# A ternary feed-forward ahead of selective scans, with decays, weight quantizing and the next norm made beside other stages

## The chip, the cores and the metric

One core of one Trainium2 chip runs the kernel in one launch. The metric is the device time in microseconds; the median of the runs is compared. The engines are TensorE (PE), VectorE (DVE), ScalarE (ACT), GpSimd (POOL) and SyncE (SP, which here only issues transfers). Each runs its own list of instructions in order and waits on semaphores.

## The reference

Four layers work on x of 2 x 1024 tokens of 256 numbers. Each normalises x and adds two results to it, an attention-like part and a feed-forward, both of the same normalised xn:

```python
xn = _layernorm(x, axis=-1)
x = x + _L2_attn_ref(xn, ...) + _L2_ffn_ref(xn, L2_ffn_w1, L2_ffn_w2, L2_ffn_w3)
```

The third layer matters here. Its first part is a selective scan (Mamba form): a projection gives z, x, B, C and dt; x, B and C pass a convolution over four tokens and silu; `dt = softplus(dt + dt_bias)`, the decay is `a = exp(dt * -exp(A_log))`, the state follows `s = a * s + dt * x * B` along the tokens for 32 heads, and `y = C s + D x` is gated, normalised by groups and projected out, with a bias `b_out`. Its second part is a ternary feed-forward:

```python
q = lambda w: jnp.clip(jnp.round(w / (jnp.mean(jnp.abs(w)) + 1e-8)), -1, 1)
hidden = jax.nn.sigmoid(x @ q(w1).T) * (x @ q(w2).T)      # 704 columns
out = hidden @ q(w3).T
```

Since both parts read the same xn and are added to x, either may be computed first. The fourth layer (attention and 16 experts with a router) starts from the norm of that x.

## The kernel before

Everything lies in SBUF: `X` (16 row groups of 128 tokens), `XNT` (the normalised input, transposed, 2 x 2048 columns) and the weights of the layer at work. `stages()` (L2693) gives a list of stages; every engine walks through all of them in that order. Inside a stage engines meet by counting semaphores; a `Barrier` ends it on all four compute engines. SP follows the same list and only waits where a stage's `sp` says so.

The stages around the change, with the line numbers of the profile:

- `Ffn`, the feed-forward of layer 2. A *step* makes 128 hidden columns for 512 tokens (a tile): two gate and two up matmuls (L368, L373), silu on ScalarE (L395), the product on VectorE (L408). Two PSUM banks each for gate and up let TensorE run two steps ahead. A tile has eight steps; the down products of a tile (L384) and the norm of its rows stand between steps of the next one. The norm (`Norm`) takes statistics per row group (L287, L290), a root by `pow` on POOL (L311), scaled rows on VectorE (L305), transposes on TensorE (L269) and a copy into `XNT` on ScalarE (L280).
- `MambaBias` adds `b_out` to the 16 row groups of X on POOL (L1379). `MambaSteps` makes the decays: 32 matmuls of 32 columns for dt (64 instructions, L1407), a chain on VectorE for softplus (a polynomial after one exponential, L1438 to L1471, each operation on 128 x 512 and waiting for the one before), one more exponential, 16 transposes (L1415), copies to rows (L1474), 16 short scans (L1478), a split into two rounded halves (L1430, L1489), and the scaling of the output weights by the norm weights on VectorE (L1484).
- `MambaScan`, 32 steps of 512 tokens for four heads. Each engine's order comes from the table `AT`: a kind of work at step n stands at time n plus a number, and `order()` sorts by that time. Transfers for `Crep` are issued by SP (L1947). At its end SP loads the ternary weights w1 and w2 (L1954).
- `Quantize`: loads w3 (L2015), means of absolute values for three blocks of weights (VectorE L1993, summed over partitions by a matmul with ones L1978), thresholds, then comparison and difference (L2003, L2005). ScalarE and POOL split XNT into a rounded high half and the rest (L1985, L2012).
- `Ternary`: like `Ffn` with six steps to a tile, eight rounded matmuls a step (L2058, L2063: high and low half of the input). ScalarE takes the sigmoid (L2092) and rounds VectorE's product (L2106) to a high half (L2095); POOL subtracts to get the low half (L2131). Both halves go into the down products (L2076), whose result VectorE adds to X (L2117). Three buffers hold products; ScalarE's order is sigmoid n, high half n:

```python
            e.activation(self.tmp[n % 3][:r, :], self.net.PS[:r, n % 2, :], ACT.Sigmoid).then_inc(self.s.sem, 1)
            w.wait_ge(self.m, n + 1)
            w.wait_ge(self.d, 2 * (tt - 1))
            e.activation(self.H[tt % 2][:r, 0, f, :], self.prod[n % 3][:r, :], ACT.Copy).then_inc(self.hi.sem, 1)
```

  The norm of layer 4 stands between its steps and behind its last tile, as in `Ffn`.
- Behind its barrier SP loads 14 of 16 experts' weights (`LoadExperts`, L2173), POOL adds a bias (L2188), and `Router` and `Attend3` begin (L2232).

## Time and profile before

| | us |
|---|---|
| median of 3 runs (lowest, highest) | 2967.41 (2967.40, 2970.79) |
| the profiled execution, its own time | 2965.47 |
| its span | 2963.70 |
| TensorE busy, share of the span | 2740.9, 92% |
| VectorE | 1660.4, 56% |
| ScalarE | 1061.1, 36% |
| GpSimd | 927.2, 31% |
| mean granted TensorE clock | 0.959 |

The 40 slices of the page give a tenth of busy time per engine in 74 us; the third layer's second half lies in slices 22 to 36. A matmul in fp32 shows as two instructions, one with rounded operands as one. Ends of matmuls are modelled, so a busy TensorE isn't TensorE at its peak, but a gap in front of one is a wait. A granted clock of 1.00 is 2.4 GHz, 0.50 is 1.2 GHz. Times in the views count from the start of the span.

### The profile page before, as it was taken

To read this page: it belongs to the slowest core of one execution; us is meant where nothing else is said; L and a number is where in the kernel's file an instruction comes from. 1 tells how busy PE (TensorE), PEld (TensorE's weight loads), DVE (VectorE), ACT (ScalarE), POOL (GpSimd) and SP (SyncE) were. 2 spreads that over 40 slices of the span, in tenths; PEclk is the share of its full clock that TensorE was granted. 3 is DMA by queue.
4 is the path that set the end of the run, shared out by engine and by line. 5 is a ranking of instruction groups with operands and counts; after the bars stand their busy time and mean duration, and the time that the engine had idled before them with its cause. 6 is when DMAs were issued, how large, how long until landed. Compare 5 with 4: busy or idle time off the path is not lost. (4 is left out here: it accounts for less than half of the span.)

```text
span 2963.7 us, 35157 instructions
## 1 busy us (share of the span) xinstructions
PE 2740.9 (92%) x13440; PEld 1709.2 (58%) x13440; DVE 1660.4 (56%) x3223; ACT 1061.1 (36%) x1937; POOL 927.2 (31%) x905
## 2 busy tenths in 40 slices
PE   5899989999999999999999993999999996969997
PEld 3555554665556555556555662566666664746665
DVE  4665672225575574665661227888878884433224
ACT  1445453113444443544442102343434433312222
POOL 3221210002232232232220011566666666442004
PEclk9999999998999999999999996999999998969998
DMA  4133121003000000000001000000000001061223
GB/s 129 28 51 59 24 49 57 0 25 116 1 1 1 1 1 0 1 1 1 15 1 69 1 29 5 18 13 14 15 15 12 15 12 34 7 250 58 66 65 100
DMA packets 53366, 100.64 MB, mean 34 GB/s; under 512 B 10128, under 2 KB 34832, under 8 KB 52048
## 3 DMA queue, kind: packets, MB, share of 16 engines
q1 hardware_dynamic: 49608, 88.94, 10.7%
q0 software_dynamic: 3072, 8.39, 0.9%
q10 hardware_dynamic: 520, 1.07, 0.3%
q8 instruction: 107, 1.75, 0.2%
q14 instruction: 59, 0.48, 0.1%
HBM read 54.32 MB, written 18.61 MB: 25 GB/s over the span
## 5 line engine op out<-in xcount | busy, mean ns | idle before, releaser
L1154 PE MATMUL ps<-back 128*128 128x512 f32 x576 | 292.0, 596 | 0.3 <-ACT back L1195 0.3
L1195 ACT ACTIVATE back<-ps 128x512 f32<-128x512 f32 x288 | 170.1, 597 | 266.0 <-PE ps L1145 264.4
L825 DVE TENSOR_REDUCE front<-ps 128x1 f32<-128x512 f32 (+3 forms) x384 | 195.6, 552 | 99.7 <-PE ps L679 76.9
L1190 ACT ACTIVATE back<-ps,front 128x128 f32<-128x128 f32 (+7 forms) x256 | 189.1, 739 | 77.0 <-DVE front L1235 74.9
L1145 PEld LDWEIGHTS ps<-front,back 128*128 128x128 f32 x1152 | 140.8, 141 | 118.5 <-issue 94.8
L1278 POOL TENSOR_TENSOR back<-back 128x512 f32<-128x512 f32 x72 | 91.4, 1270 | 359.7 <-DVE back L1223 359.6
L1288 POOL TENSOR_SCALAR back<-back,front 128x128 f32<-128x128 f32 (+5 forms) x192 | 142.6, 746 | 191.3 <-DVE front L1254 188.5
L1235 DVE TENSOR_REDUCE front<-ps 128x1 f32<-128x128 f32 (+7 forms) x256 | 194.0, 758 | 8.8
L784 ACT ACTIVATE back<-ps 128x1024 f32<-128x1024 f32 (+1 forms) x192 | 151.8, 811 | 129.5 <-PE ps L701 128.7
L1822 DVE TENSOR_TENSOR_SCAN back<-ps,back 128x512 f32<-128x512 f32 x128 | 155.7, 1217 | 47.4 <-PE ps L1646 47.4
L1145 PE MATMUL ps<-front,back 128*128 128x128 f32 x1152 | 170.5, 273 | 3.6 <-DVE back L1260 3.6
L1228 DVE TENSOR_TENSOR ps<-ps,front 128x128 f32<-128x128 f32 x256 | 76.0, 297 | 166.1 <-PE ps L1136 166.1
L1633 PE MATMUL ps<-front 128*128 128x512 f32 x320 | 147.8, 606 | 13.9 <-DVEq L174 12.9
L676 PE MATMUL ps<-rounded 128*128 128x512 f32 (+3 forms) x384 | 144.8, 413 | 16.4 <-DMA rounded<-rounded 12.2
L1126 PE MATMUL ps<-front 128*128 128x512 f32 x320 | 151.2, 597 | 0.0
L1136 PE MATMUL ps<-front,back 128*128 128x512 f32 (+3 forms) x384 | 145.8, 491 | 4.0 <-POOL back L1278 4.0
L1136 PE MATMUL ps<-back 128*128 128x512 f32 (+3 forms) x384 | 145.0, 486 | 0.0
L896 POOL TENSOR_SCALAR_AFFINE_SELECT back<-back 128x256 f32<-128x256 f32 x128 | 51.8, 408 | 294.1 <-ACT back L784 294.0
L408 DVE TENSOR_TENSOR back<-back,ps 128x512 f32<-128x512 f32 x64 | 44.0, 687 | 164.4 <-PE ps L373 156.1
L395 ACT ACTIVATE back<-ps 128x512 f32<-128x512 f32 x64 | 38.2, 597 | 255.8 <-PE ps L368 255.8
L311 POOL TENSOR_TENSOR back<-back,front 128x4 f32<-128x4 f32 x8 | 8.1, 1014 | 388.0 <-DVE back L293 388.0
L1674 PE MATMUL ps<-front 128*128 128x512 f32 x256 | 127.0, 618 | 0.0
(308 smaller groups left out, 5764.5 us busy)
## 6 DMA issues: line engine op xcount, KB each, us to landing
whole<-l_w SPq DMA_DIRECT2D x32, 512.0 KB, 14.5
front<-back SPq DMA_DIRECT2D x128, 64.0 KB, 2.0
rounded<-rounded SPq DMA_DIRECT2D x120, 64.0 KB
rounded<-front SPq DMA_DIRECT2D x120, 64.0 KB
xg<-front SPq DMA_DIRECT2D x1, 6016.0 KB, 31.7
front<-xg SPq DMA_DIRECT2D x47, 128.0 KB, 2.2
yg<-front SPq DMA_DIRECT2D x47, 128.0 KB, 1.7
front<-l_win SPq DMA_DIRECT2D x1, 4640.0 KB, 13.4
```

The source lines that it names most:

```text
L676: t = e.matmul(o[:, 0:n], self.QS[:, s, h, qt], self.KS[:, s, h, 512 * r:512 * r + n], start=True, stop=not last, skip_group_check=True)
L784: e.activation(self.PT[j % 2][:, 2 * a:2 * a + 2, c:512], PS[:, 2 * a:2 * a + 2, c:512], ACT.Exp).then_inc(A.sem, 1)
L825: e.tensor_reduce(self.nm[u % 2][:, r, t, h:h + 1], self.bank(step)[:, 0:n], AX.X, ALU.max, negate=True).then_inc(D.sem, 1)
L1126: t = e.matmul(o, W, XNT[:, k, tok], start=(k == 0), stop=(k == 1))
L1136: t = e.matmul(s[:, c:c + m], self.Q[:, h, qt * 128:qt * 128 + 128], self.Kt[G % 2][:, c:c + m], start=True, stop=True)
L1145: t = e.transpose(p[:, h * 128:h * 128 + 128], self.P[n % 2][:, h, j * 128:j * 128 + 128], net.ident)
L1154: e.matmul(PS[:, 7, :], self.V[:, j, G % 4 * 128:G % 4 * 128 + 128], self.turned(("turn", n, j)), start=(j == 0), stop=(j == qt)).then_inc ...
L1190: e.activation(self.P[n % 2][:, h, :nk], s[:, :nk], ACT.Exp, bias=st[:, 0, h:h + 1], scale=1.0, accum_out=st[:, 1, h:h + 1]).then_inc(A.se ...
L1195: e.activation(self.turned(step), self.bank(step), ACT.Copy).then_inc(A.sem, 1)
L1235: e.tensor_reduce(self.st[n % 2][:, 0, h:h + 1], s[:, :nk], AX.X, ALU.max, negate=True).then_inc(D.sem, 1)
L1633: t = e.matmul(p, m.Win[:, k, col:col + 128], XNT[:, k, tok], start=(k == 0), stop=(k == 1))
L1822: e.tensor_tensor_scan(m.LT[:, h, four, :].rearrange("p a b -> p (a b)"), self.bank(step, self.B), m.ident4, 0.0, ALU.mult, ALU.add).then_ ...
```

## The change

The ternary feed-forward moves ahead of the scans, and three bodies of work move into stages with other work:

- *Quantizing* is no stage any more. Its loads (w1 and w2 in one transfer, w3 in another) are issued ahead of those of layer 3's weights, at the start of layer 2's feed-forward. `Quantize.dve_piece` is called behind each product of that stage: reductions at steps 3, 4, 5, thresholds at 7, comparison and difference of a block at 8, 16 and 24; TensorE sums over partitions behind step 6, all three blocks in one small matmul.
- *The decays* are no stage any more. TensorE makes the dt products ahead of the first ternary step, VectorE the first four operations (`dve_begin`); the rest is cut up behind the products of steps 1 to 22 (`dve_piece`), exponentials behind the sigmoids of steps 0 and 11 (`act_piece`), transposes behind steps 13 to 16. The chain has 15 operations where it had 24, since additions and multiplications are fused; the reciprocal is cut in two. ScalarE scales the output weights (steps 10 to 17) instead of VectorE. The bias `b_out` is added by POOL, two row groups behind each low half of steps 0 to 7.
- *The ternary stage* splits its input tile by tile (`split`), two tiles ahead, keeps the halves of nine products, and ScalarE rounds product n-1 behind sigmoid n. It has no norm.
- *The norm of layer 4* is given places in the scans' order (`NORM`): statistics of groups 0 and 1 at 17 and 18, of 2 and 3 at 32.6 and 33.6; rows and transposes behind the last gate product (`wait_read`).
- *Layer 4's loads* are issued ahead of the barrier: the small ones behind the last product of the scans, the 14 experts' behind the last result of the scans on the three other engines. The memset of the first columns of `RAW` moves to the start of the scans.

```diff
@@ class Load
+        self.net, self.pairs, self.after = net, pairs, []
     def sp(self, e, w):
+        for signal, n in self.after:
+            w.wait_ge(signal, n)
         for dst, src in self.pairs:
             e.dma_start(dst, self.net.ins[src]).then_inc(self.arrived.sem, 16)
...
@@ class Ffn
...
+                if self.side:
+                    self.side.pe_piece(e, w, n)
+                if self.side:
+                    self.side.dve_piece(e, w, n)
...
@@ class MambaSteps (MambaBias is gone)
+    def pe_begin(self, e, w):
         net, m = self.net, self.m
+        p = net.PS[:, 6, :]
         w.wait_ge(m.load.arrived, m.load.total)
         for i in range(NT):
             for k in range(2):
                 t = e.matmul(p[:, i * 32:i * 32 + 32], net.XNT[:, k, i * 128:i * 128 + 128], m.Win[:, k, 4608:4640],
                              start=(k == 0), stop=(k == 1))
         t.then_inc(self.mm.sem, 1)
+    def pe_piece(self, e, w, n):
+        net, j = self.net, n - 13
+        if 0 <= j < 4:
+            w.wait_ge(self.a, 1)
+            w.wait_ge(self.lin, 1)
             w.wait_ge(self.r, j - 1)
             for i in range(4):
+                t = e.transpose(net.PS[0:32, 6 + j % 2, i * 128:i * 128 + 128], self.W[1][:, j * 4 + i, :], net.ident)
             t.then_inc(self.turned.sem, 1)
+    def act_piece(self, e, w, n):
+        m, W = self.m, self.W
+        if n == 0:
+            w.wait_ge(self.lin, 4)
+            e.activation(W[2], W[1], ACT.Exp).then_inc(self.exp.sem, 1)
+            e.activation(m.dv[:, 3, :], m.dv[:, 3, :], ACT.Exp).then_inc(self.exp.sem, 1)
+        elif n == 11:
+            w.wait_ge(self.a_in, 1)
+            e.activation(W[1], W[1], ACT.Exp, scale=-1.0).then_inc(self.a.sem, 1)
...
+        if 10 <= n < 18:
+            w.wait_ge(m.late.arrived, 16)
+            for k in (2 * n - 20, 2 * n - 19):
+                e.activation(m.Wout[:, k, :], m.Wout[:, k, :], ACT.Copy, scale=m.nw[:, k:k + 1])
+    def dve_begin(self, e, w):
+        net, m, W, c = self.net, self.m, self.W, self.lin
         wide = lambda r: m.dv[:, r:r + 1, :].broadcast_to([128, 16, 32])
+        w.wait_ge(m.load.arrived, m.load.total)
+        e.tensor_tensor(m.bm, m.bin, m.mup, ALU.mult)
         w.wait_ge(self.mm, 1)
+        e.tensor_tensor(W[0], net.PS[:, 6, :].rearrange("p (a b) -> p a b", a=16), wide(0), ALU.add).then_inc(c.sem, 1)
         w.wait_ge(c, 1)
+        e.tensor_tensor(W[0], W[0], wide(1), ALU.mult).then_inc(c.sem, 1)
         w.wait_ge(c, 2)
+        e.tensor_tensor(W[0], W[0], wide(2), ALU.add).then_inc(c.sem, 1)
         w.wait_ge(c, 3)
+        e.scalar_tensor_tensor(W[1], W[0], -1.0, W[0], ALU.mult, ALU.min).then_inc(c.sem, 1)
+    def dve_piece(self, e, w, n):
+        net, m, W, R, c = self.net, self.m, self.W, self.rows, self.chain
+        wide = lambda r: m.dv[:, r:r + 1, :].broadcast_to([128, 16, 32])
+        if n == 1:
+            w.wait_ge(self.exp, 1)
+            e.tensor_scalar(W[3], W[2], 2.0, None, ALU.add).then_inc(c.sem, 1)
+            w.wait_ge(c, 1)
+            e.reciprocal(W[3][:, 0:8, :], W[3][:, 0:8, :]).then_inc(c.sem, 1)
+        elif n == 2:
+            e.reciprocal(W[3][:, 8:16, :], W[3][:, 8:16, :]).then_inc(c.sem, 1)
+        elif n == 3:
+            w.wait_ge(c, 3)
+            e.tensor_tensor(W[3], W[2], W[3], ALU.mult).then_inc(c.sem, 1)
+            w.wait_ge(c, 4)
+            e.tensor_tensor(W[4], W[3], W[3], ALU.mult).then_inc(c.sem, 1)
+        elif n == 4:
+            w.wait_ge(c, 5)
+            e.tensor_scalar(W[5], W[4], 2.0 / 17.0, None, ALU.mult).then_inc(c.sem, 1)
+        elif 5 <= n < 10:
+            for i in ((0,), (1, 2), (3, 4), (5, 6), (7,))[n - 5]:
+                k = (15, 13, 11, 9, 7, 5, 3, 1)[i]
+                w.wait_ge(c, 6 + i)
+                e.scalar_tensor_tensor(W[5], W[5], 2.0 / k, W[4] if k > 1 else W[3], ALU.add,
+                                       ALU.mult).then_inc(c.sem, 1)
+        elif n == 10:
+            w.wait_ge(c, 14)
+            e.scalar_tensor_tensor(m.dt, W[0], 0.0, W[5], ALU.max, ALU.add).then_inc(c.sem, 1)
+            w.wait_ge(c, 15)
+            w.wait_ge(self.exp, 2)
+            e.tensor_tensor(W[1], m.dt, wide(3), ALU.mult).then_inc(self.a_in.sem, 1)
+        elif 14 <= n < 18:
+            j = n - 14
             w.wait_ge(self.turned, j + 1)
+            e.tensor_copy(R[0:32, j * 512:j * 512 + 512], net.PS[0:32, 6 + j % 2, :]).then_inc(self.r.sem, 1)
+            w.wait_ge(self.r, j + 1)
+            for i in range(4 * j, 4 * j + 4):
+                o = slice(i * 128, i * 128 + 128)
+                e.tensor_tensor_scan(R[32:64, o], R[0:32, o], net.ones[0:32, :], 1.0, ALU.mult,
+                                     ALU.mult).then_inc(self.prod.sem, 1)
+        elif n == 18:
+            w.wait_ge(self.prod, 16)
+            e.memset(R[0:32, 0:2048:128], 0.0).then_inc(self.prod.sem, 1)
...
+    def pool_begin(self, e, w):
         m, ident = self.m, self.net.ident
         e.memset(m.mhalf, -0.5)
         e.tensor_tensor(m.pair, ident[:, 0:64], ident[:, 64:128], ALU.add)
+        for i in range(4):
+            e.tensor_copy(m.ident4[:, i * 128:i * 128 + 128], ident)
...
@@ class MambaScan
+    NORM = {"pe": {"turn": (32.5, 32.6, 33.3, 34.2)}, "act": {"xnt": (32.6, 32.7, 33.4, 34.3)},
+            "dve": {"stats": (17.0, 18.0, 32.6, 33.6), "rows": (32.0, 32.1, 33.2, 34.0)},
+            "pool": {"root": (17.5, 18.5, 32.7, 33.7)}}
+    def __init__(self, net, mem, norm, clear):
...
+        beside = [k for kinds in self.NORM.values() for k in kinds]
+        self.pn, self.an, self.dn, self.gn = [{s: i + 1 for i, s in enumerate(s for s in o if s[0] not in beside)}
+                                              for o in (p, a, d, g)]
+        for kind, places in self.NORM[engine].items():
+            for r, t in enumerate(places):
+                add(t, kind, r)
+    def wait_read(self, w):
+        for s in range(2):
+            w.wait_ge(self.products, self.pn["gate", self.N - 1, s])
+            elif kind == "turn":
+                w.wait_ge(self.results, self.dn["end", self.N - 1, 1])
+                w.wait_ge(self.results, self.dn["h", self.N - 1, 2])
+                self.norm.pe_turn(e, w, n)
+            elif kind == "xnt":
+                self.wait_read(w)
+                self.norm.act_out(e, w, n)
+            elif kind == "stats":
+                half = (14, 15, 30, 31)[n]
+                w.wait_ge(self.clear.done, 16)
+                w.wait_ge(self.pooled, self.gn["out", half, 0])
+                w.wait_ge(self.pooled, self.gn["out", half, 1])
+                self.norm.dve_stats(e, w, n)
+            elif kind == "rows":
+                self.wait_read(w)
+                self.norm.dve_rows(e, w, n)
+            elif kind == "root":
+                self.norm.pool_root(e, w, n)
...
@@ class Quantize
+        self.load = Load(net, "w_ffn3", [(W12, "l2_w12"), (self.W3, "l2_w3")])
+    def pe_piece(self, e, w, n):
+        if n == 6:
+            w.wait_ge(self.sum, 3)
+            e.matmul(self.net.PS[:, 6, 0:3], self.net.ones, self.st[:, 0:3], start=True, stop=True).then_inc(self.all.sem, 1)
+    def dve_piece(self, e, w, n):
+        st = self.st
+        if n in (3, 4, 5):
+            w.wait_ge(self.load.arrived, 32)
+            e.tensor_reduce(st[:, n - 3:n - 2], self.all3[n - 3][0], AX.XY, ALU.add,
                             apply_absolute_value=True).then_inc(self.sum.sem, 1)
+        elif n == 7:
...
+        elif n in (8, 16, 24):
+            k = n // 8 - 1
...
+            w.wait_ge(self.thr, 2)
+            w.wait_ge(self.high, k)
+            e.tensor_scalar(tm, W, st[:, 9 + k:10 + k], None, ALU.is_lt).then_inc(self.low.sem, 1)
+            w.wait_ge(self.low, k + 1)
+            e.scalar_tensor_tensor(Q, W, st[:, 6 + k:7 + k], tm, ALU.is_gt, ALU.subtract).then_inc(self.high.sem, 1)
...
@@ class Ternary
+        order = self.order = Order()
+        order.add("split", 0)
+        order.add("split", 1)
         for tt in range(5):
             for f in range(6 if tt < 4 else 0):
+                order.add("up", tt, f)
+                if f == 3 and tt:
+                    order.add("down", tt - 1, 0)
+                if f == 4 and tt:
+                    order.add("down", tt - 1, 2)
+                if f == 2 and 0 < tt < 3:
+                    order.add("split", tt + 1)
+        order.add("down", 3, 0)
+        order.add("down", 3, 2)
...
+        self.steps.pe_begin(e, w)
+                w.wait_ge(self.first, tt + 1)
+                w.wait_ge(self.rest, tt + 1)
+                self.steps.pe_piece(e, w, n)
...
+    def high(self, e, w, n):
+        r = self.rows(n % 6)
+        w.wait_ge(self.m_, n + 1)
+        w.wait_ge(self.d, 2 * ((n - 9) // 6 + 1))
+        e.activation(self.H[n % 9][:r, 0, :], self.prod[n % 3][:r, :], ACT.Copy).then_inc(self.hi.sem, 1)
     def act(self, e, w):
...
+            elif step[0] == "up":
+                _, tt, f = step
+                r = self.rows(f)
+                w.wait_ge(self.g, n + 1)
+                w.wait_ge(self.m_, n - 2)
+                e.activation(self.tmp[n % 3][:r, :], self.net.PS[:r, n % 2, :], ACT.Sigmoid).then_inc(self.s.sem, 1)
+                if n:
+                    self.high(e, w, n - 1)
+                self.steps.act_piece(e, w, n)
+        self.high(e, w, 23)
...
+                w.wait_ge(self.hi, n - 2)
+                self.steps.dve_piece(e, w, n)
...
+            if step[0] == "split":
+                XP = self.XP[n % 2]
+                w.wait_ge(self.first, n + 1)
+                w.wait_ge(self.u, 6 * (n - 1))
+                e.tensor_tensor(XP[:, 1], net.XNT[:, :, n * 512:n * 512 + 512], XP[:, 0],
+                                ALU.subtract).then_inc(self.rest.sem, 1)
+                if n == 1:
+                    self.steps.pool_begin(e, w)
+                    w.wait_ge(self.m.load.arrived, self.m.load.total)
+            elif step[0] == "up":
+                r = self.rows(step[2])
+                w.wait_ge(self.hi, n + 1)
+                w.wait_ge(self.d, 2 * ((n - 9) // 6 + 1))
+                e.tensor_tensor(self.H[n % 9][:r, 1, :], self.prod[n % 3][:r, :], self.H[n % 9][:r, 0, :],
+                                ALU.subtract).then_inc(self.lo.sem, 1)
+                for i in range(2 * n, min(2 * n + 2, NT)):
+                    e.tensor_tensor(net.X[:, i, :], net.X[:, i, :], self.m.bout, ALU.add).then_inc(self.biased.sem, 1)
...
@@ def stages
     m = Mamba(net)
-    out += [m.load, Ffn(net, Wgu, Wd, f, Norm(net, work=beside, inside=True)), Barrier(net)]
-    out += [m.late, MambaBias(net, m), MambaSteps(net, m), Barrier(net)]
-    scan = MambaScan(net, m)
-    q = Quantize(net, m, scan)
-    out += [scan, Barrier(net), q, Barrier(net)]
-    m = Memory3(net)
+    q = Quantize(net)
+    out += [q.load, m.load, Ffn(net, Wgu, Wd, f, Norm(net, work=beside, inside=True), side=q), Barrier(net)]
+    out += [m.late, Ternary(net, m, q, MambaSteps(net, m)), Barrier(net)]
+    last = Memory3(net)
+    scan = MambaScan(net, m, Norm(net, last.XN, CONST0 + 784, inside=True), clear)
+    m = last
     weights = LoadExperts(net, 0, 14)
-    out += [m.load, Ternary(net, q, Norm(net, m.XN, m.AW, inside=True), m.MW), Barrier(net)]
+    m.load.after = [(scan.products, len(scan.pn))]
+    weights.after = [(scan.activations, len(scan.an)), (scan.results, len(scan.dn)), (scan.pooled, len(scan.gn))]
+    out += [scan, m.load, weights, Barrier(net)]
     bias = Bias3(net, m)
-    out += [weights, bias]
+    out += [bias]
     router = Router(net, m, clear)
     late = LoadExperts(net, 14, 16, weights.arrived)
-    late.after = (router.qk, 4)
+    late.after = [(router.qk, 4)]
     x = Experts(net, m, router, weights)
     first = [(b, qt) for qt in range(6) for b in range(2)]
-    last = [(b, qt) for qt in (6, 7) for b in range(2)]
+    rest = [(b, qt) for qt in (6, 7) for b in range(2)]
     out += [router, late, Attend3(net, m, router, bias, first), Barrier(net), x, Stored(net, x), Barrier(net),
-            Attend3(net, m, router, bias, last, True)]
+            Attend3(net, m, router, bias, rest, True)]
     return out
```

## Rows read from the trace of the kernel before

**Rows 1.** Windows: stretch and length in us, busy us (instructions), TensorE's granted clock, DMA.

```profile
1768.40:1821.60 53.20, 17.56 (x80) 15.62 (x80) 33.87 (x70) 4.85 (x8) 12.31 (x23) 0.53 0.11 40
1821.60:2499.00 677.40, 660.75 (x4864) 418.54 (x4864) 537.99 (x616) 274.36 (x449) 421.82 (x280) 0.98 0.06 16
2499.00:2521.60 22.60, 1.73 (x6) 1.50 (x6) 15.68 (x18) 4.27 (x8) 11.86 (x8) 0.56 0.10 35
2521.60:2616.70 95.10, 83.06 (x416) 65.50 (x416) 37.37 (x84) 32.61 (x53) 34.95 (x28) 0.93 0.02 6
```

**Rows 2.** Timeline, TensorE, decay stage: start us, us, engine, line, operation, shapes, count.

```profile
1768.47 13.86 PE L1407 MATMUL ps<-front 128*128 128x32 f32 x64 [1.15 <-ACTq L170]
...
1805.00 3.70 PE L1415 MATMUL ps<-front,back 128*32 128x128 f32 x16 [22.68 <-ACT back L1425]
```

**Rows 3.** Timeline, TensorE, ternary stage.

```profile
2521.60 2.07 PE L2058 MATMUL ps<-rounded 128*128 128x512 f32 x4 [3.44 <-DVEq L174]
...
2525.18 1.37 PE L2058 MATMUL ps<-rounded 128*128 128x512 f32 x4
...
2527.31 1.08 PE L2058 MATMUL ps<-rounded 128*128 128x512 f32 x4
...
2540.06 7.22 PE L2076 MATMUL ps<-rounded 128*128 128x256 f32 x48
...
2600.54 8.75 PE L2076 MATMUL ps<-rounded 128*128 128x256 f32 x48 [2.87 <-issue]
```

**Rows 4.** Timeline, VectorE, second feed-forward; in brackets the idle time before.

```profile
1606.04 0.69 DVE L408 TENSOR_TENSOR back<-back,ps 128x512 f32<-128x512 f32 x1 [2.75 <-PE ps L373]
```

**Rows 5.** Groups by line and form, decay stage: busy us, mean ns, idle before, releasers.

```profile
L1379 POOL TENSOR_TENSOR front<-front,back 128x256 f32<-128x256 f32 x16 | 11.0, 723 | 0.0
...
L1461 DVE TENSOR_TENSOR back<-back 128x512 f32<-128x512 f32 x7 | 4.8, 693 | 0.2
...
L1452 DVE RECIPROCAL back<-back 128x512 f32<-128x512 f32 x1 | 3.4, 3352 | 0.0
...
L1422 ACT ACT_TABLE_LOAD x1 | 1.3, 1283 | 17.4 <-DVE back L1447 17.4
```

**Rows 6.** Groups by line and form, ternary stage.

```profile
L2131 POOL TENSOR_TENSOR rounded<-front,rounded 128x512 fp32r<-128x512 f32 x20 | 25.8, 1289 | 32.1 <-ACT rounded L2095 32.1
```

**Rows 7.** Timeline of all engines, two places early in the scans.

```profile
1855.03 1.26 POOL L1913 TENSOR_TENSOR back<-back,front 128x512 f32<-128x512 f32 x1 [12.98 <-ACT front L1764]
1855.04 2.86 DVE L1857 TENSOR_TENSOR back<-back,front 128x1536 f32<-128x1536 f32 x1 [0.25 <-ACT front L1764]
...
1872.53 1.76 DVE L1857 TENSOR_TENSOR back<-back,front 128x1536 f32<-128x1536 f32 x1
...
1872.64 2.77 POOL L1913 TENSOR_TENSOR back<-back,front 128x512 f32<-128x512 f32 x1 [7.66 <-DVE back L1850]
```

**Rows 8.** Timeline of all engines, end of the ternary stage.

```profile
2610.05 1.40 DVE L287 BATCH_NORM_STATS2 front<-front 128x6 f32<-128x256 f32 x4
...
2612.02 1.01 POOL L311 TENSOR_TENSOR front<-front 128x4 f32<-128x4 f32 x1 [11.58 <-DVE front L293]
...
2615.60 1.02 ACT L280 ACTIVATE front<-ps 128x1024 f32<-128x1024 f32 x1 [15.59 <-PE ps L269]
```

**Rows 9.** Timeline of all engines, end of the scans.

```profile
2492.14 1.02 PE L1719 MATMUL ps<-front 128*128 128x2 f32 x8 [2.31 <-POOL front L1923]
...
2497.67 1.26 POOL L1935 TENSOR_TENSOR front<-front 128x512 f32<-128x512 f32 x1 [0.21 <-ACT front L1796]
```

**Rows 10.** Groups by line and form, quantizing stage.

```profile
L1993 DVE TENSOR_REDUCE front<-front 128x1 f32<-128x1408 f32 x2 | 3.2, 1612 | 15.8 <-ACTq L170 15.8
...
L2005 DVE SCALAR_TENSOR_TENSOR rounded<-front 128x1408 fp32r<-128x1408 f32 x2 | 4.2, 2123 | 0.1
```

**Rows 11.** DMA issues: tiles, queue, count, KB each, median us from issue to landing.

```profile
front<-l_w SPq DMA_DIRECT2D x1, 1408.0 KB, 6.2
```

**Rows 12.** Timeline, TensorE, start of the scans.

```profile
1821.62 12.75 PE L1633 MATMUL ps<-front 128*128 128x512 f32 x24 [12.92 <-DVEq L174]
```

More of the change, by code:

```diff
@@ L2014, in sp @@
[L2014 to L2026 removed]
+            w.wait_ge(self.gam, 1)
```

293 lines of the change are left out of this document (75 added, 218 removed).

## The prediction

> **What bounds the kernel now.** I began with the page's 40 slices: TensorE is nearly always busy and its clock nearly always at the upper level, except in a few slices. Then I cut the third layer into its stages [rows 1]; the reader sees there which engine fills each. From 1768.4 to 1821.6 us (bias and decays) TensorE works 17.6 of 53.2 us at a granted clock of 0.53, while VectorE works through one dependent chain. From 2499.0 to 2521.6 (quantizing) TensorE has 1.7 us of work. In the scans and in the ternary feed-forward TensorE is busy 661 of 677 and 83 of 95 us. So two stretches, 53.2 + 22.6 us, have TensorE waiting on work of VectorE that needs no result of a scan, and the stretch 2499.0 to 2616.7 (117.7 us) lies behind the scans.
>
> **What goes.** The decay stage, 53.2 us, and all between scan end and expert stage, 117.7 us: 170.9 us.
>
> **What comes, 1: the ternary stage in its new place.** It opens with the 64 small matmuls for dt, 13.9 us at the clock of that stretch [rows 2]; the first split of the input runs beside them. Then, from the ternary stage as it runs now [rows 3]: seven steps of eight matmuls lie between 2527.31 and 2540.06, 1.82 us each, so 24 steps are 43.7; the first step took 3.58 and the second 2.13 at the rising clock, together 2.1 more; three pairs of down products at 7.2 and the last at 8.75 make 30.3; before the last one TensorE waits 2.9 for the halves of the last product. The 16 transposes of the decays go between steps, 3.70 us at the low clock [rows 2], so 1.9 at the upper one. The last add, 0.69 by its form [rows 4], and the barrier are 0.8. Sum: 13.9 + 43.7 + 2.1 + 30.3 + 2.9 + 1.9 + 0.8 = 95.6 us if nothing added is felt.
>
> It will be felt. A step lasts only 1.82 us, and VectorE already has one multiply of 0.69 in it (from PSUM). Its pieces come on top: two halves of the reciprocal (3.35 in all), some 14 operations of 0.69 in the chain's form [rows 5] and, at steps 14 to 17, copies and four short scans, about 2 us a step. POOL subtracts for 1.29 per step [rows 6] and now also adds the bias to two row groups, 2 x 0.69 (11.0 us by 16) [rows 5], so steps 0 to 7 cost POOL 2.67 each. Queued behind these: VectorE's product n waits for POOL's low half n-3 (three buffers), and TensorE's step n+2 waits for product n. POOL can't start before ScalarE has done sigmoid 0, two exponentials, sigmoid 1 and the first high half: with three table loads of 1.28 [rows 5], four passes of 0.6 and 2.1 for the first products at the low clock, 8.6 us after the dt products, near 1791 us. And POOL and VectorE don't overlap freely when both read two SBUF operands [rows 7]: in the first pair POOL came first (1.26), and VectorE's operation behind it took 2.86; in the second VectorE came first (1.76), and POOL took 2.77 instead.
>
> Step 10 of TensorE needs low half 5. POOL's work to there is 5 x 2.67 + 1.29 = 14.6, VectorE's two-operand pieces to step 7 some 6; in turn they end at 1791 + 20.6 = 1811.6. TensorE without a stall would be there at 1782.4 + 2.1 + 10 x 1.82 = 1802.7. That is 8.9 us; a little of it overlaps, so I take 8. In the third tile ScalarE gets the third exponential with its table changes and the scaling of the output weights, and VectorE the short scans: I take 2 more, since the down products (7.2) give slack there. Bounds: below 0 (all in the idle time that VectorE and POOL have now); above 22: all two-operand work up to step 11 in turn (POOL 12 x 1.29 + 16 x 0.69 + 2.6 for a split, VectorE about 9, 38 us from 1791, against 1813.5 unstalled) gives 16, and 6 in the third tile. Value 10, stage 105.6.
>
> **What comes, 2: the norm behind the scans.** Its first half (statistics of groups 0 and 1) goes into VectorE's order in mid-scan. There TensorE fills the stretch and VectorE has 677 - 538 = 139 us idle [rows 1], so 2 x 2.0 us (2612.02 - 2610.05 [rows 8]) cost nothing; without that cover, 4 us. The rows and transposes of all four groups fall behind the last gate product. Now the scan ends with a variance product, two output products and POOL's last add at 2497.67 + 1.26 [rows 9]. Transposes of groups 0 and 1 are put between the variance and the outputs, and the second waits until ScalarE has copied the first: 0.9 + 1.0 + 0.9 and two hand-overs, 3.0 us later for all that follows. Then the last group's statistics, root, rows, transposes and copy take 2616.62 - 2610.05 = 6.6 us, as they do now at the end of the ternary stage [rows 8]. Together 9.6; bounds 6.6 (the first transposes lie in TensorE's present wait of 2.31 for POOL's square) and 12 (transposes at the low clock, 1.94 for a group).
>
> **What comes, 3: small ones.** Beside the second feed-forward VectorE waits 2.75 us of each step of 3.44 for TensorE [rows 4]. A reduction of 1.6 us fits there, and so does a comparison with its difference (2.12 us [rows 10]), at worst with one step's overrun, for which two PSUM buffers exist. The weights come with two transfers ahead of the layer's others; 1408 KB took 6.2 us to land [rows 11], and the first reader stands behind the product of rows 4, four steps of 3.44 into the stage. One more small matmul: +0.5 (0 to 2). The scan stage now starts after dense matmuls instead of an idle stretch. Its first 24 took 12.75 us [rows 12] where the steps of rows 4 (eight such in 3.44) give 10.3, and VectorE's first tap waits for two of them: -2 (0 to -3). The expert weights are issued some 7 us ahead of the barrier instead of behind it. On SP they pass only that barrier; behind them stand a load that waits for router products and loads that wait for the scatter: 0.
>
> **Sum** against the profiled execution: 2965.5 - 170.9 + 105.6 + 9.6 + 0.5 - 2.0 = 2908.3. The runs shown have a median 1.9 above that execution, so 2910.
>
> **Rivals.**
> *Everything is covered.* The pieces fit into the idle time (2 us felt), and the transposes into the tail (6.6): 2965.5 - 170.9 + 97.6 + 6.6 - 1.5 + 1.9 = 2899. For it: VectorE is busy 37 and POOL 35 of 95 us there now. Against: these are averages, the load sits in the first 18 steps.
>
> *The pieces stand in turn with POOL throughout.* 22 us of stalls, the tail at 12, no gain at the scan's start: 2965.5 - 170.9 + 117.6 + 12 + 0.5 + 1.9 = 2927. For it: both pairs of rows 7 are fully one after the other. Against: half of VectorE's work reads PSUM or one operand, and the down products give slack of 7.2 us per tile. The Trainium skill, page "SBUF — State Buffer", section "Who interferes with whom", says the same as a rule: a VectorE instruction with two SBUF inputs and a POOL instruction that reads SBUF exclude each other for a whole instruction, and whoever starts first goes first. The trace agrees (2.77 against 1.26); by the rule alone, with no slack, the time is this rival's.
>
> *Slower: TensorE's clock stays low.* Place: the ternary stage behind its 13.9 us of small matmuls, at a clock that was 0.53 over that stretch [rows 1]. If TensorE, stalled by its neighbours, got the lower level (1.2 GHz) all through, its 43.7 + 30.3 + 1.9 us of dense work double, the stalls and the ramp vanish in them: stage 95.6 - 2.1 + 75.9 = 169.4, time 2965.5 - 170.9 + 169.4 + 9.6 + 0.5 + 1.9 = 2976. It decides from 69 of those 76 us on (170.9 - 9.6 - 0.5 = 160.8 are left for the stage, of which 93.5 are used). For it: the stretch ahead is idle and low. Against: the same stage starts at the same low level now, behind a stretch at 0.56 [rows 1], and was at full rate from the third step [rows 3].
>
> That the change doesn't do what it says can't be excluded for one part: if the chain of decays ended behind the last ternary step, TensorE would idle again at the end. Its last piece is at step 22 of 23, so that is in the bounds above.
>
> **How the numbers follow.** Forecast 0.52 (own range 2903 to 2919), everything covered 0.21, all in turn 0.23, low clock 0.04. The range runs from 2895 to 2930: both neighbours lie in it, the low clock and what I mis-sized beyond them don't. About 0.2% (6 us) is what measurement can tell from no change. Faster 0.95, within 0.2% 0.01, slower 0.04.
>
> **What would show it.** After the second feed-forward: 64 small matmuls near 14 us, then ups with no stretch without TensorE. Right: between steps 3 and 12 TensorE waits for VectorE's products, and these for POOL's subtraction, some 8 us in all; the stage lasts about 105 us. The scan stage about 677 + 8 us, followed by the expert stage's first matmul with nothing between. Scan steps in the middle of the stage keep their length. Wrong if the ternary stage is under 98 or over 115 us, if the clock is low past its third step, if the scan's interior grows by over 5 us (VectorE's order is then the bound there), or if the second feed-forward grows by over 2 us (a load or a reduction is late). The stages ahead and the experts should be unchanged; a difference there of over 3 us would be one that I haven't foreseen.

## The result and the profile after

| | before | after |
|---|---|---|
| median of 8 runs each, us | 2967.41 (2963.28 to 2970.79) | 2913.53 (2906.26 to 2922.79) |
| ratio, 95% interval | | 0.9822 (0.9807 to 0.9837) |
| profiled execution, us (span) | 2965.47 (2963.70) | 2904.32 (2902.6) |

The forecast was 2910, in a range of 2895 to 2930. The profiled execution of the kernel after was faster than all eight of its runs: it is 61.1 us shorter in the span, the medians differ by 53.9.

Windows of the kernel after: second feed-forward, ternary stage, scans, router and experts. Columns as in [rows 1].

```profile
1589.28:1766.05 176.77, 170.44 (x546) 101.39 (x546) 53.04 (x105) 24.16 (x37) 4.05 (x4) 0.99 0.10 42
1766.05:1870.07 104.02, 94.14 (x465) 76.69 (x465) 62.40 (x78) 46.97 (x80) 58.45 (x50) 0.89 0.06 21
1870.07:2554.44 684.37, 662.26 (x4896) 421.09 (x4896) 552.48 (x668) 278.82 (x453) 428.68 (x285) 0.98 0.07 17
2554.44:2902.60 348.16, 308.26 (x1290) 211.92 (x1290) 116.78 (x309) 81.45 (x170) 74.19 (x85) 0.90 0.32 109
```

The decay stage, the quantizing and the ternary stage behind the scans [rows 1] are gone; one stage of 104.0 us has come, and the scans last 684.4 instead of 677.4.

TensorE in that stage, timeline: start us, us, engine, line, operation, shapes, count, in brackets the wait before and who ended it.

```profile
1766.05 13.86 PE L1392 MATMUL ps<-front 128*128 128x32 f32 x64 [1.15 <-ACTq L170]
1779.72 2.05 PE L2085 MATMUL ps<-rounded 128*128 128x512 f32 x4
...
1795.56 1.20 PE L2090 MATMUL ps<-rounded 128*128 128x512 f32 x4 [1.05 <-DVE back L2142]
...
1802.49 1.20 PE L2090 MATMUL ps<-rounded 128*128 128x512 f32 x4 [1.19 <-DVE back L2142]
1805.46 5.12 PE L2102 MATMUL ps<-rounded 128*128 128x256 f32 x24 [1.77 <-POOL rounded L2170]
...
1823.28 1.20 PE L2085 MATMUL ps<-rounded 128*128 128x512 f32 x4 [1.16 <-ACT back L2125]
...
1861.88 7.29 PE L2102 MATMUL ps<-rounded 128*128 128x256 f32 x48 [2.88 <-issue]
1870.07 10.57 PE L1647 MATMUL ps<-front 128*128 128x512 f32 x24 [0.90 <-DVEq L174]
```

The small matmuls for dt are those of [rows 2]. Between 1795 and 1806 stand the waits that were forecast (1.05, 1.19 and 1.77, 4.0 in all), the longest for POOL, and the down products behind it took 5.12 us instead of 3.6, at a granted clock of 0.66. All waits between steps add up to 6.1 us (two of 0.52 and 0.41 aren't shown), with the slow products to 7.6; the expectations below call these 7.6 the waits. The wait ahead of 1861.88 was there before, too [rows 3]. The first 24 matmuls of the scans took 10.57 us (12.75 in [rows 12]).

POOL and VectorE in the same stage:

```profile
1787.05 1.55 POOL L2170 TENSOR_TENSOR rounded<-back,rounded 128x512 fp32r<-128x512 f32 x1 [13.84 <-ACT rounded L2111]
1788.56 1.44 POOL L2173 TENSOR_TENSOR front<-front,back 128x256 f32<-128x256 f32 x2
...
1803.61 1.70 POOL L2170 TENSOR_TENSOR rounded<-back,rounded 64x512 fp32r<-64x512 f32 x1
...
1793.23 1.67 DVE L1454 TENSOR_TENSOR front<-front 128x512 f32<-128x512 f32 x1
...
1798.93 2.91 DVE L1462 SCALAR_TENSOR_TENSOR front<-front 128x512 f32<-128x512 f32 x2
...
1805.44 0.69 DVE L2142 TENSOR_TENSOR back<-back,ps 128x512 f32<-128x512 f32 x1 [1.25 <-POOL rounded L2170]
1806.05 4.26 DVE L1462 SCALAR_TENSOR_TENSOR front<-front 128x512 f32<-128x512 f32 x2
```

POOL starts its first low half at 1787.05 and ends the sixth at 1805.31. VectorE's pair of pieces, 0.69 each when alone [rows 5], took 4.26 at 1806.05. The first two of TensorE's waits end with products that followed directly on drawn-out pieces in VectorE's own queue (the 1.67 and the 2.91); only around the third wait did a product (1805.44) wait for POOL's low half, as the prediction had it for all.

End of the scans, TensorE and POOL, answering [rows 8] and [rows 9]:

```profile
2535.12 1.02 PE L1733 MATMUL ps<-front 128*128 128x2 f32 x8 [2.46 <-POOL front L1955]
2536.01 1.59 PE L271 MATMUL ps<-front 128*128 128x128 f32 x8
2538.71 1.97 PE L271 MATMUL ps<-front 128*128 128x128 f32 x8 [1.11 <-ACT front L282]
2540.47 4.98 PE L1743 MATMUL ps<-front,back 128*128 128x256 f32 x16
...
2546.41 1.26 POOL L1967 TENSOR_TENSOR front<-front 128x512 f32<-128x512 f32 x1 [0.46 <-ACT front L1814]
...
2554.44 5.73 PE L2273 MATMUL ps<-front 128*128 128x16 f32 x26 [1.15 <-ACTq L170]
```

From the last variance product (2535.12) to the first matmul of the router (2554.44) 19.3 us pass; from 2492.14 to the barrier at 2499.0 it was 6.9 [rows 9]. The output products took 4.98 us.

| term, us | forecast | measured in the profile after |
|---|---|---|
| removed | -170.9 | -170.9 |
| ternary stage | +105.6 | +104.0 |
| scans up to the last variance | -2.0 | -5.5 (670.5 to 665.05) |
| from there to the barrier | +9.6 | +12.5 |
| second feed-forward | +0.5 | +0.3 |
| stages ahead; router and experts | 0 | -2.6; +1.2 |
| sum | -57.2 | -61.0 |

### The profile page after: what moved, and what is told of

Same layout as the page of the kernel before. It is cut to its first block and busy times, and to the rows that moved or that the text cites. A ratio compares the mean times of both kernels' runs of the same rounds, so it can differ in the third digit from the quotient of the medians.

```text
span 2902.6 us, 35158 instructions
## 1 busy us (share of the span) xinstructions
PE 2732.8 (94%) x13436; PEld 1705.2 (59%) x13436; DVE 1663.7 (57%) x3193; ACT 1070.8 (37%) x1952; POOL 933.3 (32%) x901
## 3 DMA queue, kind: packets, MB, share of 16 engines
q10 hardware_dynamic: 520, 1.07, 0.3%
## 6 DMA issues: line engine op xcount, KB each, us to landing
front<-xg SPq DMA_DIRECT2D x47, 128.0 KB, 2.2
yg<-front SPq DMA_DIRECT2D x47, 128.0 KB, 1.7
```

## The experiments

Where nothing else is said, lengths are from one profile each; "into the stage" counts from the first dt matmul. The code ahead of the second feed-forward is the same in all these kernels, yet that stage began between 1587.9 and 1597.4 us in their profiles, so whole times of single runs tell little and stage lengths are compared.

### One part undone: the quantizing alone, the decays alone

Edit 1, a stage of its own that runs the same pieces:

```diff
-Ffn(net, Wgu, Wd, f, Norm(...), side=q), Barrier(net)
+Ffn(net, Wgu, Wd, f, Norm(...)), Barrier(net), QuantizeAlone(q), Barrier(net)
```

> One part of the change undone: the quantizing of the ternary weights is a stage of its own between the second feed-forward and the ternary one, with a barrier on either side. If the second feed-forward covered it, as predicted (cost 0.5 there), that stage keeps its length within 0.5 us and the new one adds its whole length: three reductions of 1.6, three pairs of comparison and difference of 2.1 each plus the larger third, small steps, one barrier, 15 us by the rows of before. Rival: it was only half covered, the feed-forward gets shorter by 5 or more and the sum grows by under 10.

Measured: the feed-forward lasted 176.5 us (176.8 with the pieces), the new stage 14.4, from VectorE's first reduction to the dt matmuls:

```profile
1773.96 4.80 DVE L2015 TENSOR_REDUCE front<-back 128x1 f32<-128x1408 f32 x3 [2.24 <-ACTq L170]
...
1788.38 1.92 PE L1392 MATMUL ps<-front 128*128 128x32 f32 x8 [8.90 <-DVEq L174]
```

The cover is worth 14.1 us and costs 0.3; the term +0.5 stands.

Edit 2, the same for dt, chain, bias and weight scaling:

```diff
-out += [m.late, Ternary(net, m, q, MambaSteps(net, m)), Barrier(net)]
+out += [m.late, StepsAlone(net, m, steps), Barrier(net), Ternary(net, m, q, steps), Barrier(net)]
```

> One part of the change undone: dt, the chain of decays, the bias and the scaling of the output weights stand as a stage of their own ahead of the ternary one, in the form that the kernel after has them. By the prediction's sum the ternary stage then loses dt (13.9), the waits (7.6) and the transposes (1.9) and lasts about 82, and the new stage some 48 (before it was 53.2 with a longer chain): 27 us more than together. Rival 1: the waits in the ternary stage come from its own halves, which POOL makes at 1.3 us a step; it stays at 88 or more and the sum is 33 more. Rival 2: VectorE's work runs so much faster alone that the stage lasts 40 and the covering was worth only 19.

Its windows, decay stage and ternary stage:

```profile
1774.07:1819.52 45.45, 17.74 (x80) 15.62 (x80) 26.19 (x46) 11.23 (x25) 12.25 (x22) 0.50 0.13 47
1819.52:1902.07 82.55, 75.17 (x384) 60.60 (x384) 22.00 (x32) 32.18 (x53) 40.25 (x28) 0.95 0.00 1
```

Together 128.0, 24.0 more than the merged stage; the pair of last down products took 7.29 in both, so the clock blurs this by no more than the slow products of step 10 (1.5). The ternary stage alone has no wait behind its first split but the one at its end, and lasts 82.6, as forecast. The size of the decay stage was missed by 2.5 (and the two lengths expected, 82 and 48, make 26 more than the merged stage, not 27). So of 45.4 us of decays 24.0 are covered and 21.4 stayed: dt is 13.9 of it, the waits with the slow products 7.6, the transposes 1.9 by their term; the other way go 3.7 us in which the ternary stage alone waits for its first split, which dt now covers; 1.7 are spread over the steps.

### What makes the waits: POOL's queue or VectorE's pieces

Edit 1: all bias additions at POOL's beginning.

```diff
+                    for i in range(NT):
+                        e.tensor_tensor(net.X[:, i, :], net.X[:, i, :], self.m.bout, ALU.add)...
-                for i in range(2 * n, min(2 * n + 2, NT)):
...
```

> POOL adds all 16 bias rows at its beginning, in the stretch of 13.8 us in which it stands idle (1773.2 to 1787.05 in the kernel after), instead of two behind each of its first eight low halves. In the kernel after the ternary stage lasts 104.0 us and TensorE's waits in it add up to 7.6. Theory (the prediction's): low halves come late because POOL's queue holds 16 x 0.69 us of additions between them, and VectorE's two-operand pieces are in its way; without the additions the waits at steps 6 to 11 (1.05, 1.19, 1.77, and the slow first down products, 1.5) go and the stage lasts about 99 us. Rival 1: VectorE's own pieces are too long for a step of 1.82 us whatever POOL does; the stage stays at 103 to 104. Rival 2: the additions collide with the four operations at VectorE's beginning and push the first product back; 104 or more.

Edit 2: the chain on one group of 16.

```diff
-e.reciprocal(W[3][:, 0:8, :], W[3][:, 0:8, :])
+e.reciprocal(W[3][:, 0:1, :], W[3][:, 0:1, :])
...
```

> Left out: the decay chain on VectorE (two reciprocals, two squares, eight fused multiply-adds) works on one of 16 groups only, with the same instructions and waits, so the decays are not those of the reference. The additions of the bias stay between POOL's low halves. If the stall needs both, POOL's longer queue and VectorE's pieces in its way, the stage falls from 104.0 to about 100, as with the bias moved. If POOL's queue alone makes it (2.67 us a step against 1.82), it stays at 103 to 104. If VectorE's pieces alone make it, it falls to about 98.

Both edits:

> Both edits together: bias at POOL's beginning, decay chain on one of 16 groups (decays not those of the reference). This is the stage with nothing added at steps 2 to 12: 104.0 - 7.6 of waits - 1.5 of slow down products + about 2 that stay at the last tiles = 97 us by the prediction's sum (its unstalled figure is 95.6). If the two edits add up, each by itself gives half of the 7; if they share one cause, each by itself gives nearly all of it. Rival: the waits come from the splitting into halves itself, and the stage stays over 101.

The last pair of down products takes 7.3 to 12.7 us by its clock (next section), so its start is compared. It came 95.8 us into the stage in the kernel after (95.1 in a second profile of it), 94.0 with the bias early, 95.2 with the small pieces, 92.2 with both. The length of the stage itself, 103.6, missed the expected 99; its waits fell from 6.1 to 4.7, and the down products at step 10 took 3.6. Two lines of the run with the bias early, POOL and VectorE:

```profile
1777.97 11.01 POOL L2167 TENSOR_TENSOR front<-front,back 128x256 f32<-128x256 f32 x16
...
1785.49 4.03 DVE L1433 TENSOR_TENSOR front<-front 128x512 f32<-128x512 f32 x1
```

Rival 2 is here: VectorE's second operation stands from 1785.49 until POOL's additions have ended (1788.98), and the first steps come later: two waits of 0.9 follow, and the matmuls behind them are slow (up to 1.91 instead of 1.07). In the run with the small pieces:

```profile
1804.25 1.27 POOL L2170 TENSOR_TENSOR rounded<-back,rounded 64x512 fp32r<-64x512 f32 x1
...
1810.75 1.39 POOL L2173 TENSOR_TENSOR front<-front,back 128x256 f32<-128x256 f32 x2
1813.53 1.28 POOL L2170 TENSOR_TENSOR rounded<-back,rounded 128x512 fp32r<-128x512 f32 x1 [1.39 <-ACT rounded L2111]
...
1803.64 8.55 DVE L1462 SCALAR_TENSOR_TENSOR front<-front 128x32 f32<-128x32 f32 x2
```

Two operations of 32 columns each lasted 8.55 us, until POOL's first gap (1812.14, after an unbroken queue since 1790.58). In that gap the next two took 0.41 together (1812.71). So a small piece can wait as long as a large one. POOL itself got faster: its first six low halves with their additions took 14.9 us there, near 5 x 2.67 + 1.29 = 14.6, and 18.3 in the kernel after; but the wait only moved to the next step (2.38 us for VectorE's product).

A place without that collision: the additions in the second feed-forward.

```diff
         for g in range(4):
             self.norm.pool_root(e, w, g)
+            w.wait_ge(self.norm.xn, 4 * g + 4)
+            for i in range(4 * g, 4 * g + 4):
+                e.tensor_tensor(net.X[:, i, :], net.X[:, i, :], self.bias.bout, ALU.add)
```

> All 16 bias additions go to POOL in the second feed-forward, four behind each group's normalized rows, where POOL is idle; the ternary stage has none. With the bias at POOL's beginning one of VectorE's first operations had lasted 4.03 us instead of 0.69 and the first steps came later. Theory: the queue on POOL is what the waits at steps 6 to 11 come from, and the collision at the beginning was the price of the first place; now the last down products start 92 to 93 us into the stage (95.8 in the kernel after, 94.0 with the bias early, 92.2 with the small pieces as well). Rival: VectorE's pieces keep the waits; 94 or more.

The last down products began 91.5 us into the stage, with VectorE's pieces at full size (92.2 with the small ones and the early bias). The feed-forward became 0.7 longer, as POOL is the last at its barrier. POOL now has gaps:

```profile
1793.72 2.73 POOL L2174 TENSOR_TENSOR rounded<-back,rounded 128x512 fp32r<-128x512 f32 x2 [13.84 <-ACT rounded L2117]
1798.37 1.30 POOL L2174 TENSOR_TENSOR rounded<-back,rounded 128x512 fp32r<-128x512 f32 x1 [1.93 <-ACT rounded L2117]
1800.58 1.74 POOL L2174 TENSOR_TENSOR rounded<-back,rounded 128x512 fp32r<-128x512 f32 x1 [0.91 <-ACT rounded L2117]
```

So the queue on POOL makes most of what is lost up to step 10: the last down products start 3.6 to 4.3 us earlier than in the two profiles of the kernel after, and where that has 4.0 us of waits two are left, 0.27 and 0.84, both for VectorE's product. What the pieces cost by themselves isn't shown exactly, as no run has small pieces together with the bias in the second feed-forward; with the bias early, small pieces brought the start from 94.0 to 92.2.

### TensorE's clock behind a short wait

The same 48 matmuls behind the same wait of 2.88 us (3.33 in one) took, in the ten profiles without an edit at that place, 7.29 twice, 8.76, 10.21, and between 11.53 and 12.68 six times. The granted clock was 1.00 in the profile of the kernel after (7.29) and 0.50 in one of the slow ones (both edits of the section above):

```profile
1861.07 12.68 PE L2102 MATMUL ps<-rounded 128*128 128x256 f32 x48 [2.87 <-issue]
1874.64 13.63 PE L1647 MATMUL ps<-front 128*128 128x512 f32 x24 [0.90 <-DVEq L174]
```

The edit puts unused matmuls into that wait:

```diff
             elif step[0] == "down":
+                if (tt, i) == (3, 0):
+                    w.wait_ge(self.steps.r, 4)
+                    for k in range(11):
+                        e.matmul(PS[:, 6 + k % 2, :], q.Q12[:, 0, 0:128], XP[:, k % 2, 0, :], start=True, stop=True)
```

> TensorE gets 11 matmuls of 512 columns (their results are not used) in the 2.9 us in which it waits for the last two halves of the ternary stage. In the five profiles so far the pair of down products behind that wait took 7.29, 8.76, 11.60, 12.66 and 12.68 us with the same instructions, and the granted clock was 1.0 there in the first and 0.5 to 0.7 in the others; in the slow ones the first matmuls of the scans were slow too. Theory: the wait lets the clock fall, in most runs, and that costs 0 to 12 us; with TensorE busy the pair takes 7.3 in every profile, the scans start at full clock, and the median falls by about 6 us against the kernel after (0.2%: to 0.980 of the kernel before). Rival: the clock falls there for another reason, as a matter of chance; the pair is again between 7.3 and 12.7 and the median stays at 0.982.

Of the five profiles that it names, the one at 8.76 had a clock of 0.80, not 0.5 to 0.7, and behind the 11.60 the first matmuls of the scans weren't slow (10.57).

```profile
1866.59 2.68 PE L2099 MATMUL ps<-rounded 128*128 128x512 f32 x11
1869.69 7.29 PE L2106 MATMUL ps<-rounded 128*128 128x256 f32 x48 [0.43 <-issue]
```

The pair took 7.29, and again 7.29 in both later profiles with this filling; without it that came twice in ten. The mean of the ten is 10.6, so some 3 us are to be had. In the time this isn't clear of noise: median 2909.25, ratio 0.9795 (0.9777 to 0.9812), whose interval overlaps that of the kernel after, 0.9807 to 0.9837.

The matmuls of dt are slow as well. Put behind the first two steps:

```diff
-        self.steps.pe_begin(e, w)
...
+                if n == 1:
+                    self.steps.pe_begin(e, w)
+                self.steps.pe_piece(e, w, n - 1)
```

> The 64 small matmuls for dt stand behind the first two steps instead of ahead of them, VectorE's first operations and all pieces one step later. In the kernel after they took 13.86 us at a granted clock of 0.50, and steps 0 and 1 behind them were slow as well. Theory A: they are slow because TensorE had waited ahead of them; behind two dense steps (3.6 and 2.9 at the low clock, startable 3.6 us into the stage, when POOL's first split is done) they take about 6.9, and step 2 starts 17 to 18 us into the stage instead of 18.6 to 20.1. Theory B: matmuls this small keep the clock low whatever is ahead of them; they take 13.9, and step 2 starts at 24 or later.

TensorE and ScalarE in that run:

```profile
1774.66 8.25 PE L1392 MATMUL ps<-front 128*128 128x32 f32 x64
1782.72 2.05 PE L2084 MATMUL ps<-rounded 128*128 128x512 f32 x4
...
1785.85 0.63 ACT L1410 ACTIVATE front<-front 128x512 f32<-128x512 f32 x1 [9.54 <-DVE front L1437]
...
1862.88 11.53 PE L2103 MATMUL ps<-rounded 128*128 128x256 f32 x48 [3.33 <-issue]
```

dt took 8.25 at a mean granted clock of 0.87, nearer to theory A, and step 2 began 18.0 us into the stage (which begins at 1764.68). But the two matmul groups behind dt were slow again, 2.05 and 1.91 instead of 1.07, and ScalarE stood 9.5 us for VectorE's first operations: the last down products came 98.2 us into the stage, 2.4 later than in the kernel after. The move doesn't pay.

Filling the idle stretches at the end of the second feed-forward as well, with the kernel after as yardstick on the same chip:

```diff
+                if self.side and step[1] == 3:
+                    w.wait_ge(self.norm.out, 3)
+                    for k in range(9):
+                        e.matmul(PS[:, 6 + k % 2, :], self.Wgu[:, 0, 0:128], XNT[:, 0, 0:512], start=True, stop=True)
                 self.norm.pe_turn(e, w, step[1])
...
```

> The kernel after unchanged, on the chip and beside the runs of the next two kernels, as their yardstick. Ratio to the kernel before 0.982 as measured already; last pair of down products between 7.3 and 12.7 us, as chance has it.

> Unused matmuls in two idle stretches of TensorE: 11 in the wait ahead of the last down products of the ternary stage (as before), and 9 + 2 of 512 columns around the last transposes of the second feed-forward, where TensorE waits 4.3 us for VectorE's rows and 1.2 at the barrier; behind these lie dt (13.86 us at a clock of 0.50) and two slow steps. Theory: the idle stretch makes dt slow; now its matmuls take about 7 and steps 0 and 1 1.8 each, the last down products start 88 to 90 us into the stage instead of 95.8, and the time falls by 7 to 10 us against the kernel after, to 0.979. Rival: matmuls of 32 columns bring the clock down by themselves (behind two dense steps they still took 8.25, and the two steps behind them were slow); dt takes 8 to 14, steps 0 and 1 stay slow, and the gain is 3 us or less.

```profile
1763.41 7.89 PE L385 MATMUL ps<-front 128*128 128x512 f32 x18
1771.13 1.04 PE L271 MATMUL ps<-front,back 128*128 128x128 f32 x8
...
1774.12 10.88 PE L1400 MATMUL ps<-front 128*128 128x32 f32 x64 [0.23 <-PEq L166]
1784.82 2.05 PE L2093 MATMUL ps<-rounded 128*128 128x512 f32 x4
```

The rival holds. The nine matmuls in four-byte floats ran as 18 passes and took 7.89 us, longer than the wait, which made the feed-forward 3.1 us longer; dt began 0.23 us behind dense matmuls, its granted clock was 1.00 in its first 2.9 us and 0.50 in its last 6.3, it took 10.88, and the step behind it was slow. The gain of 3 in dt was spent on the filling: median 2911.66 against 2911.86 of the kernel after on the same chip.

### The end of the scans

```diff
-"pe": {"turn": (32.5, 32.6, 33.3, 34.2)}, "act": {"xnt": (32.6, 32.7, 33.4, 34.3)}
+"pe": {"turn": (32.42, 33.25, 33.3, 34.2)}, "act": {"xnt": (32.43, 33.25, 33.4, 34.3)}
```

> Behind the scans the transposes of group 0 go ahead of the last variance product, into TensorE's wait of 2.46 us for POOL's square, and those of group 1 behind the two output products. In the kernel after, 19.3 us lie between that variance product and the barrier, against 6.9 before. Theory 1 (the prediction's term): the transposes and the hand-over cost 3.0 us there, the stretch falls to 16.3. Theory 2 (as the trace after suggests): TensorE's clock falls in the short work between the variance and the outputs, which then take 4.98 us instead of 3.70, so moving them is worth more: about 13.9. Rival: VectorE's rows of group 0 come too late (the eight rows last till 2537.4), the variance waits for them and the stretch stays at 18 or more.

```profile
2547.11 0.95 PE L1733 MATMUL ps<-front 128*128 128x2 f32 x8
2547.93 3.70 PE L1743 MATMUL ps<-front,back 128*128 128x256 f32 x16
2551.46 1.04 PE L271 MATMUL ps<-front 128*128 128x128 f32 x8
...
2561.79 4.45 PE L2273 MATMUL ps<-front 128*128 128x16 f32 x20 [1.15 <-ACTq L170]
```

14.7 us instead of 19.3 from the variance, which itself came 0.35 later: 4.3 us gained, more than theory 1 gives. (In the eleven profiles that leave this end as it was, the stretch took 18.1 to 21.0.) The outputs took 3.70, as in the trace of before, so 1.3 of the 4.3 is the clock. Theory 2 is nearer, but not shown in full: in the next run the outputs took 5.39 in the same order, and the stretch was 15.2.

### All that helped

Transposes moved, bias in the second feed-forward, both fillings.

> What helped, together: transposes ahead of the variance and behind the outputs (4.3 us from the last gate product on), the bias in the second feed-forward (about 3), both fillings. If the gains add up, 13 to 17 us under the kernel after, 0.977 of the kernel before. If the waits only move (sigmoid 1 behind two table loads at steps 2 and 3 becomes the next wait, once dt is short), 8 to 10.

Median 2900.15, ratio 0.9782 (0.9769 to 0.9796), against 2911.86 and 0.9827 (0.9811 to 0.9843) of the kernel after on the same chip. It beats both kernels, by 11.7 us the one after, between the 13 to 17 that were expected and the 8 to 10 if waits only move; one did, a wait of 1.51 for VectorE's product at step 4, where the run with the bias moved had 0.27. From the start of the second feed-forward to the router it has 957.8 us, the kernel after 965.2 and 972.0 in its two profiles: the ternary stage 96.8 (104.0 and 107.6), the stretch behind the last variance 15.2 (19.3 and 21.0), the feed-forward 3.1 longer by its filling. A shorter filling wasn't tried.

## Why the prediction held, point by point

- **The sum** came within 4 us in the profile (-61.1 against -57.2) partly by luck: the scans gave 3.5 more than forecast, the norm cost 2.9 more, and 2.6 came from the stages ahead, where nothing was changed.
- **What goes**: 170.9, by construction.
- **Ternary stage**: 104.0 and, in the second profile, 107.6 (its last down products took 11.59) against 105.6. The place of the waits (steps 6 to 10, the longest for low half 5) was right, their size too large: 7.6 in all against 10. The 8 up to step 10 came as 4.0 of waits and 1.5 of slow down products, the 2 behind it as 2.1. Two working steps failed. POOL began 21.0 us into the stage, not 22.5, as ScalarE loaded the sigmoid's table while it waited for dt. And VectorE's pieces took 3.6 us of POOL's time up to low half 5 (18.3 against 14.6), not the 6 that I put in turn. So that half ended 39.3 us into the stage, not 43.1. The unstalled part measures 96.4 against 95.6, by two errors that cancel in part: the last down products took 1.5 less than in [rows 3], the first two steps 0.7 more, the rest is spread over the steps.
- **Everything covered** (a rival) fell with those 7.6 us. **All in turn** (a rival): the two engines do exclude each other, but 3.6 us of it was felt by POOL, not the whole. The Trainium skill, page "SBUF — State Buffer", section "Who interferes with whom", says that whoever issues first has the shared ports for a whole instruction. Here VectorE's operation of 32 columns stood behind several POOL instructions in a row, up to 8 us; how the ports pass from one instruction to the next was not measured by itself.
- **Norm behind the scans**: mis-sized. The term of 9.6 was 12.5, in the second profile of the kernel after 14.1 (20.95 - 6.86), both above the upper bound of 12. The chain at the end (6.6) came as put: 2547.77 to 2554.35. The delay ahead of it was 5.75, not 3.0: the transposes of groups 0 and 1 took 1.59 and 1.97 instead of 0.9 each, and the outputs 4.98 instead of 3.70 (the same place without them: [rows 9]). I had put the slow transposes into the bounds only.
- **Scans**: mis-sized. Up to the last variance 665.05 us instead of 670.5, forecast -2. TensorE is busy 650.2 us there instead of 656.2, so the gain is the clock. The start, which the term was for, gave 1.3 of it: the first variance product comes 61.0 us into the scans instead of 62.4. Most of the rest lies in mid-scan: before, four stretches from one variance product to the next ran 1.6 us longer at a lower clock, after, one did. One of the four, and the same stretch in the kernel after (granted clock behind the count):

```profile
2153.73:2171.22 17.49, 17.49 (x143) 0.90 0.07 16
...
2200.87:2216.74 15.87, 15.87 (x144) 1.00 0.07 18
```

  Why there are fewer isn't shown. Eight other profiles of the same scan steps lie between 665.4 and 668.4 where the first 24 matmuls took 10.57 (in one 12.06), and two at 672.5 where they took 13.63 and the first variance came 5.7 us later: a slow start can cost more than it did in the kernel before.
- **Low clock** (a rival): the level rose at the third step, as in [rows 3]. But in small the rival is real, and a sign named for being wrong, a low clock past the third step, did show: 1.5 us at step 10 in the first profile, and 0 to 5.4 us at the last down products, by chance. The Trainium skill, page "TensorE: Matmul & The Clock Gate", section "Part 1: The HAM clock gate (the "warmup" mystery)", says that the number of slow matmuls at a kernel's start varies between runs of one kernel. The traces show the same in mid-kernel: the last down products took 7.29 and 11.59 in the two profiles of the kernel after. That this is part of why the kernel after scatters over 16.5 us and the one before over 7.5 is likely, but not shown. By the rival's own bracket (160.8 - 93.5) it would have decided from 67 us on, not 69.
- **Feed-forward, experts**: +0.3 and +1.2, as put or within the 3 us allowed.

## What to carry to other kernels

Work that an engine does while TensorE waits is best moved beside a dense stage, and its price there is read from the queues: of 45.4 us of decays 21.4 stayed beside a stage whose steps last 1.82, of 14.4 us of quantizing 0.3 beside one whose steps last 3.44. When VectorE's operations with two SBUF operands meet an unbroken queue on POOL, give POOL gaps (move its work to a stage in which it idles) rather than cut VectorE's pieces. Don't take a duration behind a wait from one profile: TensorE's clock makes it vary by three quarters.

## What was not expected of the hardware

Two VectorE operations of 32 columns lasted 8.55 us together, until POOL's queue had its first gap; in the gap the next two took 0.41. And the same 48 matmuls behind the same wait of 2.88 us took 7.29 to 12.68 us; with 2.68 us of matmuls in that wait 7.29 three times out of three, while 64 matmuls of 32 columns took 10.88 us although dense work ended 0.23 us ahead of them.
